# Routed mixture of experts: the gates of a pair come by DMA and are multiplied on GpSimd

## The edit

The gates are turned as before, copied by ScalarE to SBUF unsplit, and written to a tensor in DRAM. From there two DMAs per pair bring one row each to 64 partitions, into a ring of 8 buffers. The selection matmul, its 0/1 matrix and the split of the gates are gone. GpSimd multiplies the hidden values of pairs 2 to 22 by the gates, VectorE those of 23 to 33; VectorE takes over the subtraction of the down matrices. EARLY goes from 8 to 12, and with it the ring of weights from 16 to 20 slots; the split down products are now those of pairs 2 to 22.

```diff
-class Selector:
...
-    EARLY = 8
+    EARLY = 12
     SLOTS = EARLY + 8
     SPLIT = 4
     AHEAD = EARLY + 3
     UPS = 4
     HIDDEN = 3
+    GATES = 8
...
-        for p in range(1, PAIRS):
-
-            after(eng, s.y_done, p - self.SLOTS + 1)
-            eng.dma_start(self.ring[:, p % self.SLOTS, :], m.ins["l2_w"][p]).then_inc(self.loads[p % self.SLOTS], 16)
+        for p in range(1, self.SLOTS):
+            self.load(eng, p)
+        eng.wait_ge(s.copied, 1)
+        eng.dma_start(self.told, self.wt[0:E2, :]).then_inc(s.told, 16)
+        eng.wait_ge(s.told, 16)
+        for p in range(self.SLOTS - self.GATES + SHARED, PAIRS + self.SLOTS - self.GATES):
+            self.tell(eng, p - self.SLOTS + self.GATES)
+            if p >= self.SLOTS:
+                self.load(eng, p)
...
+    def tell(self, eng, p):
+
+        if p >= PAIRS:
+            return
+        self.wait_hidden(eng, p - self.GATES)
+        e = 2 * (p - SHARED)
+        for i in range(2):
+            eng.dma_start(self.gate[i * H2:i * H2 + H2, p % self.GATES, :],
+                          self.told[e + i:e + i + 1, :].to_broadcast([H2, S])).then_inc(self.gates[p % self.GATES], 16)
...
@@ def pool
-            self.down_low(eng, p - self.EARLY + 2)
+            self.gated(eng, p - self.EARLY + 2)
+
+    def by_dve(self, n):
+
+        return n > PAIRS - self.EARLY
...
+    def gated(self, eng, n, on_dve=False):
+
+        s = self.s
+        if not SHARED <= n < PAIRS or self.by_dve(n) != on_dve:
+            return
+        if n < self.EARLY:
+            eng.wait_ge(s.early, n + 1)
+        else:
+            eng.wait_ge(s.prod, n - self.EARLY + 1)
+        self.gate_told(eng, n)
+
+        if self.parted(n - self.HIDDEN):
+            eng.wait_ge(s.h_split, n - self.HIDDEN - SHARED + 1)
+        elif n - self.HIDDEN >= SHARED:
+            eng.wait_ge(s.y_done, n - self.HIDDEN + 1)
+        eng.tensor_tensor(self.hidden(n), self.a[:, n % self.AHEAD, :], self.gate[:, n % self.GATES, :],
+                          ALU.mult).then_inc(s.hid_dve if on_dve else s.hid, 1)
...
@@ def dve
-        eng.wait_ge(s.high, 1)
-        eng.tensor_tensor(self.hl[E2:P, :], m.bank[7][0:E2, :], self.hl[0:E2, :].bitcast(F32),
-                          ALU.subtract).then_inc(s.split, 1)
...
-            n = p + 2
-            if SHARED <= n < PAIRS:
...
-                eng.tensor_tensor(self.hidden(n), self.a[:, n % self.AHEAD, :], m.bank[5 + n % 2][:, :],
-                                  ALU.mult).then_inc(s.hid, 1)
+            self.down_low(eng, p + 2)
+            self.gated(eng, p + 2, on_dve=True)
             self.hidden_rest(eng, p + 1)
...
@@ def pe
-            eng.matmul(m.bank[5 + p % 2][:, :], self.sel[:, at:at + P], self.hl, start=True,
-                       stop=True).then_inc(s.gate_ready, 1)
...
             gate_up(p + self.EARLY)
-            spread(p + 2)
             down(p)
...
@@ def act
-                eng.activation(self.hl[0:E2, :], m.bank[7][0:E2, :], ACT.Copy).then_inc(s.high, 1)
+                eng.activation(self.wt[0:E2, :], m.bank[7][0:E2, :], ACT.Copy).then_inc(s.copied, 1)
...
-    lambda m: [GeluMoe(m, 0), RotaryAttention(m), Selector(m), GeluMoe(m, 1)],
+    lambda m: [GeluMoe(m, 0), RotaryAttention(m), GeluMoe(m, 1)],
```

More of the change, by code:

```diff
@@ L823 @@
     HIDDEN = 3
+    GATES = 8
     def __init__(self, m, call):
         self.m = m
-        self.s = m.sems(f"l2f{call}", "const logits exp turned w_ready high split g_ready u_ready gate_ready silu "
-                                      "up_out early prod hid h_high h_split y_done y_out y_turned added x_split "
+        self.s = m.sems(f"l2f{call}", "const logits exp turned w_ready copied told g_ready u_ready silu "
+                                      "up_out early prod hid hid_dve h_high h_split y_done y_out y_turned added x_split "
                                       "w_high w_split down_high down_split "
-                        + " ".join(f"load{i}" for i in range(self.SLOTS)))
-        self.loads = self.s[-self.SLOTS:]
+                        + " ".join(f"load{i}" for i in range(self.SLOTS)) + " "
+                        + " ".join(f"gate{i}" for i in range(self.GATES)))
+        self.loads, self.gates = self.s[-self.SLOTS - self.GATES:-self.GATES], self.s[-self.GATES:]
+        self.told = m.nc.dram_tensor(f"gates{call}", (E2, S), F32).ap()
         self.ring, self.a, self.up, self.h, self.rw, self.eb, self.tri, self.sc, self.sb_, self.g, self.q, \
-            self.w = m.carve(
+            self.w, self.wt, self.gate = m.carve(
                 (self.SLOTS, 3 * P), (self.AHEAD, S), (self.UPS, S), (self.HIDDEN, S), (E2,), (TB, E2), (G2, G2), (TB, E2),
-                (TB, E2), (TB * E2,), (TB * E2,), (TB, E2))
-        self.xh, self.xl, self.wh, self.wl, self.hl, self.dh, self.dl, self.hid_high, self.hid_rest = m.carve(
-            (S,), (S,), (self.SPLIT, 2 * P), (self.SPLIT, 2 * P), (S,), (self.SPLIT, P), (self.SPLIT, P),
+                (TB, E2), (TB * E2,), (TB * E2,), (TB, E2), (S,), (self.GATES, S))
+        self.xh, self.xl, self.wh, self.wl, self.dh, self.dl, self.hid_high, self.hid_rest = m.carve(
+            (S,), (S,), (self.SPLIT, 2 * P), (self.SPLIT, 2 * P), (self.SPLIT, P), (self.SPLIT, P),
             (self.HIDDEN, S), (self.HIDDEN, S), of=m.parts)
-        self.sel = Selector.place(m)
         self.norm = Norm(m, m.x, m.xn)
@@ L850, in sync, with load, gate_told @@
         eng.dma_start(self.tri, m.ins["tri8"]).then_inc(s.const, 16)
-        for p in range(1, PAIRS):
-            after(eng, s.y_done, p - self.SLOTS + 1)
-            eng.dma_start(self.ring[:, p % self.SLOTS, :], m.ins["l2_w"][p]).then_inc(self.loads[p % self.SLOTS], 16)
+        for p in range(1, self.SLOTS):
[7 more added lines that the diff above has]
+                self.load(eng, p)
+    def load(self, eng, p):
+        m, s = self.m, self.s
+        if p >= PAIRS:
+            return
+        after(eng, s.y_done, p - self.SLOTS + 1)
+        eng.dma_start(self.ring[:, p % self.SLOTS, :], m.ins["l2_w"][p]).then_inc(self.loads[p % self.SLOTS], 16)
+    def tell(self, eng, p):
+        if p >= PAIRS:
+            return
[4 more added lines that the diff above has]
+                          self.told[e + i:e + i + 1, :].to_broadcast([H2, S])).then_inc(self.gates[p % self.GATES], 16)
+    def gate_told(self, eng, p):
+        n = sum(x % self.GATES == p % self.GATES for x in range(SHARED, p + 1))
+        eng.wait_ge(self.gates[p % self.GATES], 32 * n)
     def loaded(self, eng, p):
@@ L913, in hidden_high @@
             return
-        eng.wait_ge(s.hid, p - SHARED + 1)
+        self.wait_hidden(eng, p)
         after(eng, s.y_done, p - self.HIDDEN + 1)
@@ L940, in pool, with wait_hidden @@
             self.low(eng, p + self.SPLIT)
-            self.down_low(eng, p - self.EARLY + 2)
+            self.gated(eng, p - self.EARLY + 2)
+    def by_dve(self, n):
+        return n > PAIRS - self.EARLY
+    def wait_hidden(self, eng, n):
+        if n < SHARED:
+            return
+        if self.by_dve(n):
+            eng.wait_ge(self.s.hid_dve, n - (PAIRS - self.EARLY))
+        else:
+            eng.wait_ge(self.s.hid, n - SHARED + 1)
+    def gated(self, eng, n, on_dve=False):
+        s = self.s
+        if not SHARED <= n < PAIRS or self.by_dve(n) != on_dve:
+            return
+        if n < self.EARLY:
+            eng.wait_ge(s.early, n + 1)
+        else:
+            eng.wait_ge(s.prod, n - self.EARLY + 1)
[6 more added lines that the diff above has]
+                          ALU.mult).then_inc(s.hid_dve if on_dve else s.hid, 1)
     def dve(self, eng, ch):
@@ L1111, in silu @@
                 eng.wait_ge(s.y_done, before + 1)
-            after(eng, s.hid, before - SHARED + 1)
+            self.wait_hidden(eng, before)
             eng.activation(self.a[:, p % self.AHEAD, :], m.bank[1 + p % 2][:, :], ACT.Silu).then_inc(s.silu, 1)
```

## The program it belongs to

```python
scores = sigmoid(xf @ router_w.T)              # 512 tokens, 64 experts
# the best 4 of 8 groups, of these the best 8 experts; w = their scores, normalised
g = ragged_dot(sorted_x, gate_w, group_sizes)  # 64 experts, 128 -> 64
u = ragged_dot(sorted_x, up_w, group_sizes)
o = ragged_dot(silu(g) * u, down_w, group_sizes)
o = o * w.reshape(-1)[order][:, None]
routed = zeros_like(xf).at[tok].add(o)
x = x + 0.5 * (silu(xf @ sh_gate_w) * (xf @ sh_up_w) @ sh_down_w + routed)
```

## Baseline

| what | value |
|---|---|
| median of 3 runs (lowest, highest) | 1087.98 us (1079.55, 1124.03) |
| span of the profiled execution, slowest core | 1092.0 us |
| spans of the eight cores in it | 1074.2 to 1092.0 us |
| TensorE, VectorE, ScalarE, GpSimd busy | 81%, 53%, 41%, 31% |
| DMA moved | 70.54 MB, mean 65 GB/s |
| first call of the routed mixture | 612 to 711 us |
| second call | 800 to 897 us |
| TensorE busy from 644 to 700 us | 55.04 of 56 us, granted clock 1.00 |
| GpSimd, VectorE, ScalarE busy in the same stretch | 34.63, 49.15, 37.54 us |
| DMA in that stretch | 61 GB/s at 21% of the engines' time |
| last down product of the first call ends | near 708 us |
| GpSimd ends its eighth early product in the first call | 633.8 us |
| GpSimd writes the 0/1 matrix (7.04 us), then waits | 4.02 us for VectorE |
| load of one pair's weights, 192 KB | lands 2.4 us after issue (median) |

### Its profile

The page is one execution under the profiler, slowest core; times in us unless marked ns, Lnnn a source line. Parts: engine busy times, 40 slices in busy tenths (PEclk is TensorE's granted clock), DMA queues, the critical chain, the costliest instruction groups (busy, mean ns, idle before and its releaser), DMA issues. The chain is left out here.

```text
span 1092.0 us, 13631 instructions; the slowest of 8 cores (1074.2 to 1092.0 us)
## 1 busy us (share of the span) xinstructions
PE 881.4 (81%) x4351; PEld 625.1 (57%) x4351; DVE 577.2 (53%) x1492; ACT 443.2 (41%) x988; POOL 338.4 (31%) x432
## 2 busy tenths in 40 slices
PE   4546778689489799999789779977758986968988
PEld 2224555457368335566578557637746755835767
DVE  4333433345454573444344678745487867746635
ACT  2324444343176013444266547431055733215532
POOL 1012332232132342222432557203165610005510
PEclk9657878889689897999879889967978997968989
DMA  3799989992210320000120313010031202200001
GB/s 105 66 149 151 166 149 166 156 151 82 96 61 1 108 75 1 1 2 1 59 80 20 123 44 88 1 34 1 1 124 51 80 0 74 59 2 1 2 21 29
DMA packets 38248, 70.54 MB, mean 65 GB/s; under 512 B 5009, under 2 KB 16289, under 8 KB 38050
## 3 DMA queue, kind: packets, MB, share of 16 engines
q1 hardware_dynamic: 38178, 69.68, 29.6%
HBM read 52.72 MB, written 16.94 MB: 64 GB/s over the span
## 5 line engine op out<-in xcount | busy, mean ns | idle before, releaser
L1230 ACT ACTIVATE arena<-arena,small 128x512 f32<-128x512 f32 (+3 forms) x160 | 105.5, 659 | 206.0 <-DVE small L1218 205.8
L1188 POOL TENSOR_SCALAR arena<-arena,small 128x512 f32<-128x512 f32 (+3 forms) x160 | 100.4, 628 | 259.6 <-DVE small L1240 259.6
L75 PE MATMUL bank<-parts 128*128 128x512 f32 (+1 forms) x354 | 149.2, 421 | 21.0 <-ACT arena L591 9.7
L1218 DVE CUSTOM_DVE_ANT_0 arena<-bank,arena 128x512 f32<-128x512 f32 (+3 forms) x128 | 75.4, 589 | 164.3 <-PE bank L1205 87.5
L1289 PE MATMUL bank<-arena 128*32 128x128 f32 (+1 forms) x1088 | 161.5, 292 | 0.0
L1289 PEld LDWEIGHTS bank<-arena 128*32 128x32 f32 (+1 forms) x1088 | 116.9, 124 | 60.5 <-issue 40.8
L76 PE MATMUL bank<-parts 128*128 128x512 f32 (+1 forms) x354 | 141.1, 399 | 0.0
L79 PE MATMUL bank<-parts 128*128 128x512 f32 (+1 forms) x354 | 140.9, 398 | 0.0
L1258 PE MATMUL bank<-mats,arena 128*128 128x128 f32 x544 | 103.6, 311 | 4.4 <-POOL arena L1188 4.2
L75 PEld LDWEIGHTS bank<-parts 128*128 128x128 f32 x354 | 71.6, 202 | 45.4 <-issue 25.1
L1552 PE MATMUL bank<-parts 96*128 96x512 f32 x64 | 37.8, 611 | 61.9 <-ACT arena L1537 60.9
(11 more groups left out here) (302 smaller groups left out, 1584.6 us busy)
## 6 DMA issues: line engine op xcount, KB each, us to landing
shift<-arena SPq DMA_DIRECT2D x16, 1026.0 KB, 16.2
arena<-shift SPq DMA_DIRECT2D x16, 1024.0 KB, 16.5
arena<-in_l_w SPq DMA_DIRECT2D x68, 192.0 KB, 2.4
arena<-in_l_w SPq DMA_DIRECT2D x16, 514.0 KB, 5.2
arena<-in_l_w SPq DMA_DIRECT2D x9, 384.0 KB, 3.2
arena<-in_l_qk SPq DMA_DIRECT2D x8, 258.0 KB, 2.7
arena<-in_l_w SPq DMA_DIRECT2D x9, 128.0 KB, 2.1
arena<-in_rotary SPq DMA_DIRECT2D x1, 1024.0 KB, 4.7
```

Source lines behind the costliest of these rows:

```text
L75: pe.matmul(out, wh, xh, start=start, stop=False)
L1188: eng.tensor_scalar(sc, sc, self.at(self.rc, i), 1.0, ALU.mult, ALU.mult).then_inc(s.scaled, 1)
L1218: eng.tensor_tensor_reduce(self.slot(self.sc, i), self.banks[i % len(self.banks)][:, 0:self.width(i)], self.extra(n, q), self.factor(n), 3 ...
L1230: eng.activation(sc, sc, ACT.Exp, scale=-1.0, bias=self.at(self.stats, i), accum_out=self.at(self.sums, i)).then_inc(s.exp, 1)
```

## Expected

GpSimd, at 2.0 to 2.45 us per pair, was to bound the routed mixture, ending it at 694 to 702 us instead of 708. Taking 9 to 10 us per call, 19 in two, gave 1088 - 19 = 1069 us, range 1053 to 1084.

## Timing with the edit

Run time went up by 2.4%.

The changed kernel takes 1113.2 us (median of four runs, 1106.85 to 1138.71) beside 1106.01 us for four runs of the kernel before (1079.55 to 1166.53); the ratio is 1.0244, interval 1.0135 to 1.0352. The medians lie closer together than that because in some executions of either kernel the cores of one die are slowed, and the ratio leaves such executions out. The forecast was 1069 us, between 1053 and 1084: the change made the kernel slower, not faster.

A forecast was written before the change was run, and what follows sets the result against it.

The forecast's parts named there:

- its price of a pair, 2.0 to 2.45 us: Routed mixture: GpSimd's gated product and weight remainder cost 2.0 us per pair undisturbed, 2.45 with one delay by VectorE.
- That twelve pairs ahead fill 5.5 us of TensorE's idle time: Start of each call: four more early pairs, 6 matmuls each, fill 5.5 of TensorE's 8.1 us wait for router weights.
- That GpSimd would set the pace, busy 2.0 to 2.1 us per pair: Gated pairs: GpSimd's product, 1.35 us, plus weight remainders, 0.77, take 2.0 to 2.1 us, against TensorE's 2.05.
- That GpSimd suffers from VectorE, 0.45 us per pair: Gated pairs: one delay beside a two-operand VectorE subtraction raises GpSimd's cost per pair from 2.0 to 2.45 us.
- That the DRAM round trip fits beneath the early products: Before the first gated product, near 644 us: the gates' trip hides under twelve early products; a 192 KB load takes 2.4 us.
- Its start of that product, near 644 us: First call: GpSimd ends its twelfth early product near 642 us and starts the first gated product near 644.
- That taking away the selection matmul brings 7.3 us per call: TensorE in the routed mixture: one matmul of ten, 0.228 us, goes from 32 pairs, 7.3 us per call.
- The sum: Twenty-one pairs end between 684 and 692 us, the stage at 694 to 702 instead of 708; 9 to 10 us per call.
- The strongest way to the other side: Gated pairs: GpSimd held twice per pair, 2.9 us, outweighs the 5.5 us filled: 1102 us; chance of slower 0.10.

## Looking back

### Why the prediction was wrong

The main cause of the slowdown is that the gated product went to GpSimd, in exchange for the subtraction of the down matrices. With gates from DRAM and twelve pairs ahead, but these two operations where they had been, the kernel is level with the one before (1.0024); with the product on GpSimd it is 10.3 and 10.6 us longer per call and 1.0244 over all. The period per pair went from 2.30 to 3.08 us. The step of the prediction that failed is its price of a pair, 2.0 to 2.45 us: it left out GpSimd's wait for ScalarE, and it let the two engines delay each other once, and the wrong one of them.

**That twelve pairs ahead fill 5.5 us of TensorE's idle time** was nearly right: the twelve alone made a call 4.9 us shorter (0.9882, interval 0.9771 to 0.9992), and the idle time before the turn of the gates fell from 8.11 to 0.76 us.

**That GpSimd would set the pace, busy 2.0 to 2.1 us per pair** was right for the busy time: 0.74 + 1.34 us in the trace. It was wrong as a pace. The prediction took the longest sum of one engine's work for the period. In fact GpSimd waits 1.05 us in every pair: ScalarE rounds the hidden values (0.63 us, 0.54 until the next begins), for which it waits for GpSimd's product, and only then rounds the next weights (0.40 us), for which GpSimd's next remainder waits; then come that remainder and the next product. This ring of starts, 0.54 + 0.47 + 0.71 + 1.36, is 3.08 us, the measured period. Before, the gated product stood on VectorE, took 0.68 us, and did not wait behind GpSimd's remainder. When the subtraction that GpSimd delays was freed, and the queue orders left, the period stayed at 3.07 us, the sum of the ring; with the weights rounded before the hidden values, which opens the ring, it fell to 2.85 us.

**That GpSimd suffers from VectorE, 0.45 us per pair** failed in kind. In the changed kernel it is VectorE that suffers: GpSimd's product starts 0.11 us before the subtraction of the hidden values, and the subtraction takes 1.77 us instead of 0.68. It is what TensorE waits for, 16.5 us in a stretch of 50. The Trainium skill has the rule behind it, in the page "SBUF — State Buffer", section "Who interferes with whom": a VectorE instruction with two inputs in SBUF and a GpSimd instruction that reads SBUF exclude each other, and whichever is issued later is blocked until the other is through. The trace agrees in the main: with one input in PSUM the subtraction took 0.68 us next to the same product, and with the product on VectorE it was GpSimd's remainder that grew, from 0.74 to 1.14 us. The end of one and the start of the other overlap a little, as the subtraction of 0.68 us ended 0.55 us after GpSimd's product. The prediction read one direction from the trace before, where both were to be seen (the subtraction took 0.84 us there), and priced it once. All that a pair needs of both engines with two SBUF operands is 0.74 + 1.34 + 0.29 + 0.68 = 3.05 us, but this sum is no floor: with the ring opened every other pair took 2.50 us. Neither remedy alone helps much, since either limit is near 3 us: opening the ring gave 3.3 and 2.9 us per call, freeing the subtraction 2.0 and 2.3 us, both together 8.4 and 8.8 us.

**That the DRAM round trip fits beneath the early products** was not so, if by little. In the first call GpSimd was on every core through with its twelve early products and the remainders behind them and then waited 0.65 to 1.07 us for the first gates. With the product on VectorE, which has no such queue, the first one started at the same time, 37.1 us after the opening of the call, against 32.7 us where the gates come by matmul and twelve pairs are ahead. The prediction priced the trip by a single load, 2.4 us; from the issue of the write to the first gated product it took 6.17 us. Its start of that product, near 644 us or 36.3 us after the opening, was close to the 37.9 us measured on the same core. What it did not see is what TensorE does meanwhile: it idles 5.95 us before the first split down product, and its matmuls then start 0.43 us apart instead of 0.228, at a granted clock of 0.50.

By stages of the first call (medians of the eight cores), against twelve pairs ahead alone:

| stage | twelve ahead alone | gates by DMA, on VectorE | the whole change |
|---|---|---|---|
| until the operands of the first split down product | 36.9 | 40.6 | 42.0 |
| from there to those of pair 22 | 46.2 | 51.2 | 60.4 |
| the rest | 16.1 | 14.0 | 14.0 |

So the move to GpSimd cost 9.2 us in the pace of the pairs and 1.4 us in the start.

**That taking away the selection matmul brings 7.3 us per call** came to nothing. It is worth that only while TensorE sets the pace. Gates from SBUF instead of PSUM made VectorE's product an instruction with two SBUF inputs, and with it on VectorE the period was already 2.5 us; with the later start a call was 6.8 us longer than with the selection matmul in place. By the table, 3.7 us of that is the start and 5.0 us the pairs, less 2.1 us in the rest. That the 5.0 us come of the shared access to SBUF is argued from the lengthened instructions; no run took it away alone there.

**The sum** had a slip as well: twenty-one pairs at 2.0 to 2.45 us from 644 us end between 686 and 695 us, not 684 and 692, so that the terms of the prediction gave some 3 to 12 us per call rather than 6 to 14.

**The strongest way to the other side**, GpSimd and VectorE in each other's way for 2.9 us per pair and 1102 us, came closest, but partly by luck: it had GpSimd held twice per pair, and GpSimd was not held at all (1.34 and 0.74 us), VectorE was. It was given a chance of 0.10, too little: the trace of the kernel before had 1.35 + 0.77 us on GpSimd and 0.84 us for the subtraction, 2.96 us per pair, for two engines of which one was seen to delay the other.

What stays open: with ring and subtraction both out of the way a pair still takes 2.6 us in an uneven rhythm. In that trace VectorE's subtraction of the down matrices takes 1.2 to 1.4 us instead of 0.29 in some pairs, behind GpSimd's product; no run tells whether it sets the rhythm.

### What to carry to other kernels

When work moves to another engine, follow one item through all the queues it crosses and add up the ring, for the busy sum of the slowest engine is only its lower bound: here 2.08 us busy became 3.08 us per pair. Count for GpSimd and VectorE together what both do with two SBUF operands, as a warning rather than an exact pace, and take the PSUM operand that an instruction loses as a cost. When a bundle of three parts is on the table, price each alone; here the one-line part (more pairs ahead) was worth 1.2%, give or take 1.1, and the other two ate it and 2.4% more.

### What the runs showed of the hardware

- VectorE's 128x512 subtraction with both operands in SBUF took 1.77 us when a GpSimd product of 1.34 us had begun 0.11 us earlier, 0.68 us with one operand in PSUM, and GpSimd's product was not slowed by either. Which of the two is held follows the order of their starts: where VectorE's 128x512 product began 0.14 us before GpSimd's 128x256 remainder, it took 0.68 us and the remainder 1.14 us.
- A 128x512 multiplication of two SBUF operands takes 1.34 us on GpSimd and 0.68 us on VectorE.
- 128 KB written to DRAM and read back, spread over 64 partitions a row, took 6.17 us from the issue of the write to the first use.
- Two DMAs per pair that spread a 2 KB row over 64 partitions, in all 256 KB beside 192 KB of weights, did not hold GpSimd after the first gates: 158 GB/s at 51% of the DMA engines' time. From 645 to 700 us the weights' landing time rose from 2.3 to 3.1 us (median) without a wait for it in that stretch.
- TensorE's granted clock was 1.00 before it stood idle for 5.95 us and 0.50 in the 5 us behind.
